# The stage between an expert-choice threshold search and the expert loop: reordered fetches, operands in PSUM, idle products

## The edit

In the search's end and in the stage up to the third pair of experts:

- The reciprocal of the softmax sums is taken after the search's end instead of ahead of its last counts, and the probabilities are multiplied on VectorE instead of GpSimd; `rsm`, `gate_scale` and a copy of the tiles' last counts (`tails`) lie in PSUM.
- The mask of chosen tokens is the difference of neighbouring counts instead of a comparison and a sum.
- VectorE does `columns(0, 0)` as soon as the gates are done, ahead of expert 1's ranks and of the next tiles.
- GpSimd fetches tokens ahead of the gates of experts 0 and 1, expert 3's tokens ahead of expert 4's ranks, and expert 4's and 5's tokens each ahead of a scatter-add; two waits for landings are added, one goes. VectorE's `find` calls move with them.
- TensorE does 30 products that nobody reads ahead of the gates' transposes, and 11 ahead of the first expert product instead of 3 and 5 around `columns`.

```diff
--- before.py
+++ after.py
@@ -46,6 +46,7 @@
 BASE = 3
 FIRST_W1, FIRST_W2, SECOND_W1 = 3, 8, 20
 FE = 2
+BEFORE_GATES, BEFORE_FIRST = 30, 11
 
 
 def search_views(tiles):
@@ -916,7 +917,7 @@
     G = pair("G", [P, GT], FP32)
     all_gates = sb("all_gates", [P, E, GT], FP32)
     out_row = sb("out_row", [P, E, GT], I32)
-    no_gate, gate_sum, gate_scale = (sb(n, [P, NT, 1], FP32) for n in ("no_gate", "gate_sum", "gate_scale"))
+    no_gate, gate_sum = (sb(n, [P, NT, 1], FP32) for n in ("no_gate", "gate_sum"))
     B2 = pair("B2", [P, D], FP32)
     II, IO = pair("II", [P, GT], I32), pair("IO", [P, GT], I32)
     GK = pair("GK", [P, GT], FP32)
@@ -945,7 +946,7 @@
 
 
     minus_half_e = sb("minus_half_e", [P, P], FP16)
-    mx, rsm = gate_total, no_gate
+    mx = gate_total
     junk = LP
     eq = Y0[:, :, :].rearrange("p g d -> p (g d)")
     gt = picked2[:, :, :, :].rearrange("p u r q -> p (u r q)")
@@ -964,6 +965,8 @@
     y_bank = bank[6:8]
     last_bank = [bank[0], bank[1], bank[6], bank[7]]
     cnt_bank, first_ends_bank = bank[2], bank[3]
+
+    tails, rsm, gate_scale = (cnt_bank[:, 64 * k:64 * (k + 1)].rearrange("p (t o) -> p t o", o=1) for k in range(1, 4))
     ends_bank, taken_bank, gates_bank = bank[4:6], bank[6:8], bank[6:8]
 
     step_dve, bit_ready = sem("step_dve"), sem("bit_ready")
@@ -1097,8 +1100,6 @@
         for k in range(KD):
             pool.tensor_tensor(W1_1[:, 1, k, :, :], W1[:, k, :].rearrange("p (f c) -> p f c", c=P),
                                W1_1[:, 0, k, :, :].bitcast(FP32), ALU.subtract).then_inc(w1l_ready, 1)
-        pool.wait_ge(rsm_ready, 1)
-        pool.tensor_tensor(probs[:, :, :], expl, rsm[:, :, :].to_broadcast([P, NT, E]), ALU.mult).then_inc(probs_ready, 1)
 
         pool.wait_ge(first_stored, 16 * FE)
         pool.wait_ge(row_ready, 1)
@@ -1118,27 +1119,30 @@
         landed(gathered[1], 1)
         ranks(1, 0)
         landed(ranked[0], 1)
+        gather(1, 0)
+        landed(gathered[0], 2)
         lookup(first_rows[0], slot_table, row_of[:, 0, :], first_gated[0])
         landed(first_gated[0], 1)
         lookup(first_rows[1], slot_table, row_of[:, 1, :], first_gated[1])
-        gather(1, 0)
-        landed(gathered[0], 2)
+        landed(first_gated[1], 1)
         ranks(1, 1)
         landed(ranked[1], 1)
+        gather(1, 1)
+        landed(gathered[1], 2)
         pool.wait_ge(slot_stored, 16 * NC)
         ranks(2, 0)
         landed(ranked[0], 2)
-        gather(1, 1)
-        landed(gathered[1], 2)
         ranks(2, 1)
+        landed(ranked[1], 2)
+        gather(2, 0)
+        landed(gathered[0], 3)
         add_up(0, 0, True)
         landed(added, 1)
-        gather(2, 0)
-        landed(gathered[0], 3)
         ranks(3, 0)
+        landed(ranked[0], 3)
+        gather(2, 1)
+        landed(gathered[1], 3)
         add_up(0, 1, False)
-        landed(added, 2)
-        gather(2, 1)
         with pool.Fori(2, E // 2 - 2) as i:
             ranks(i + 1, 1)
             add_up(i - 1, 0, False)
@@ -1204,8 +1208,6 @@
                 decide(turn, r)
         decide(0, 30, True)
         n[0] = BASE + 3 * 31
-        dve.wait_ge(sum_ready, 4)
-        dve.reciprocal(rsm[:, :, :], tree[3]).then_inc(rsm_ready, 1)
         thr = cand[:, :].bitcast(FP32)
         dve.tensor_scalar(gt, LT, thr, None, ALU.is_gt, ALU.add, accum_out=counts[:, 0:1]).then_inc(step_dve, 1)
         dve.tensor_scalar(eq, LT, thr, None, ALU.is_equal, ALU.add, accum_out=counts[:, 1:2]).then_inc(step_dve, 1)
@@ -1225,7 +1227,7 @@
 
             dve.tensor_tensor(spread[:, lo:hi, :, :],
                               ident[:, :].rearrange("p (c e o) -> p e c o", e=E, o=1)[:, lo:hi, :, :].to_broadcast([P, hi - lo, NC, TC]),
-                              prefix[:, P - 1:CT:P].rearrange("p (a b j) -> p a b j", a=1, b=1).to_broadcast([P, hi - lo, NC, TC]),
+                              tails[:, 0:TC, :].rearrange("p (a j) b -> p a b j", a=1).to_broadcast([P, hi - lo, NC, TC]),
                               ALU.mult).then_inc(spread_ready, 1)
 
         def ends_of(lo, hi, src):
@@ -1261,10 +1263,10 @@
             dve.wait_ge(gate_step, 3)
             dve.tensor_tensor(gate_sum[:, :, :], gate_total[:, :, :], no_gate[:, :, :], ALU.add).then_inc(gate_step, 1)
             dve.wait_ge(gate_step, 4)
-            dve.reciprocal(gate_scale[:, :, :], gate_sum[:, :, :]).then_inc(gate_step, 1)
+            dve.reciprocal(gate_scale, gate_sum[:, :, :]).then_inc(gate_step, 1)
             dve.wait_ge(gate_step, 5)
             dve.tensor_tensor(gates.rearrange("p j (c e) -> p c j e", e=E), probs[:, :, :].rearrange("p (c j) e -> p c j e", j=TC),
-                              gate_scale[:, :, :].rearrange("p (c j) o -> p c j o", j=TC).to_broadcast([P, NC, TC, E]),
+                              gate_scale.rearrange("p (c j) o -> p c j o", j=TC).to_broadcast([P, NC, TC, E]),
                               ALU.mult).then_inc(gates_ready, 1)
 
         def next_rows(e, u):
@@ -1393,27 +1395,33 @@
 
         dve.wait_ge(rank_consts, 5)
         dve.wait_ge(prefix_ready, 1)
+        then(dve.tensor_copy(tails[:, 0:TC, 0], prefix[:, P - 1:CT:P]))
         spread_of(0, 2)
         dve.wait_ge(ends_done, 1)
         ends_of(0, 2, first_ends_bank[:, 0:2 * NT])
         dve.wait_ge(ends_ready, 1)
         tiles(0)
-        then(dve.scalar_tensor_tensor(eq, eq_count, need[:, 4:5], eq, ALU.is_le, ALU.mult))
-        dve.tensor_tensor(chosen, gt, eq, ALU.add).then_inc(chosen_ready, 1)
+        then(dve.tensor_scalar(need[:, 6:7], need[:, 5:6], need[:, 4:5], None, ALU.min))
+        dve.tensor_tensor(chosen[:, 0:1], prefix[:, 0:1], need[:, 6:7], ALU.subtract)
+        dve.tensor_tensor(chosen[:, 1:CT], prefix[:, 1:CT], prefix[:, 0:CT - 1], ALU.subtract).then_inc(chosen_ready, 1)
         spread_of(2, E)
+        dve.wait_ge(sum_ready, 4)
+        dve.reciprocal(rsm, tree[3]).then_inc(rsm_ready, 1)
+        dve.wait_ge(rsm_ready, 1)
+        dve.tensor_tensor(probs[:, :, :], expl, rsm.to_broadcast([P, NT, E]), ALU.mult).then_inc(probs_ready, 1)
         find_first(0)
         gate_values()
         dve.wait_ge(ends_done, 2)
         ends_of(2, 8, ends_bank[0][:, 0:6 * NT])
         ends_of(8, 16, ends_bank[1][:, :])
+        dve.wait_ge(c_loaded, 32)
+        columns(0, 0)
+        find_first(1)
         dve.wait_ge(ends_ready, 3)
         tiles(1)
         dve.wait_ge(row_ready, 2)
         next_rows(0, 0)
         next_rows(1, 1)
-        dve.wait_ge(c_loaded, 32)
-        find_first(1)
-        columns(0, 0)
         dve.wait_ge(table_ready, 1)
         dve.sem_inc(y0_ready, 1)
         for f in range(KF):
@@ -1421,24 +1429,31 @@
                 tiles(2)
             if f == 5:
                 columns(0, 1)
+            if f == KF - 1:
+                find(1, 0, 0)
+                find(1, 0, 1)
             low(0, 0, f)
+        find(1, 0, 2)
+        find(1, 0, 3)
         for f in range(KF):
-            if f < GT:
-                find(1, 0, f)
             low(0, 1, f)
 
         split_1(2, 0)
         split_1(2, 1)
         columns(1, 0)
         pick_first(0)
+        contributions(0, 0, True)
+        split_2(1)
         pick_first(1)
         find_gates(1, 0)
+        for f in range(KF):
+            if f == GT:
+                for r in range(GT):
+                    find(1, 1, r)
+                find_gates(1, 1)
+            low(1, 0, f)
         for r in range(GT):
-            find(1, 1, r)
-        find_gates(1, 1)
-        contributions(0, 0, True)
-        split_2(1)
-        hidden(1, 0)
+            find(2, 0, r)
         tiles(3)
 
         split_1(3, 0)
@@ -1683,13 +1698,13 @@
                   start=True, stop=True)
         pe.matmul(ends_bank[1][:, :], ones16[:, :], spread[:, 8:16, :, :].rearrange("p e c j -> p (e c j)"),
                   start=True, stop=True).then_inc(ends_done, 1)
+        keep_clock(BEFORE_GATES)
         pe.wait_ge(gates_ready, 1)
         for j in range(TC):
             ins = pe.transpose(gates_bank[j // 4][:, P * (j % 4):P * (j % 4 + 1)], gates[:, j, :], ident[:, :])
         ins.then_inc(gates_t_done, 1)
-        keep_clock(3)
         columns(0, 0, True)
-        keep_clock(5)
+        keep_clock(BEFORE_FIRST)
         up(0, 0, range(5), True)
         columns(0, 1)
         up(0, 0, range(5, KF), True)
```

## What the kernel has to compute

```python
x = x + xattn(layernorm(x), ctx)                     # 32 x 256 tokens of 256
x = x + ffn(layernorm(x))

def ffn(x):                                          # n_tokens 8192, d 256, E 16, F 1024
    xn = xf / rms * norm_weight
    logits = xn @ router_weight.T + router_bias
    probs = softmax(logits)
    _, idx = top_k(logits.T, 512)                    # 512 tokens of each expert
    xe = xn[idx]
    h = gelu(einsum('ecd,efd->ecf', xe, fc1_weight) + fc1_bias[:, None, :])
    y = einsum('ecf,edf->ecd', h, fc2_weight) + fc2_bias[:, None, :]
    gates = take_along_axis(probs.T, idx, axis=1)
    output = zeros.at[flat_idx].add(y * gates)       # scatter-add over the experts
    gate_sums = zeros.at[flat_idx].add(gates)
    return where(gate_sums > 0, output / gate_sums, output)
```

## Baseline

| quantity | value |
|---|---|
| median of 3 runs | 1034.24 us (1031.43 to 1042.13) |
| profiled execution: time, span | 1031.64 us, 1029.9 us |
| busy in the span: PE, VectorE, GpSimd, ScalarE | 881.1, 771.2, 589.0, 523.4 us |
| mean granted TensorE clock | 0.934 |
| PE busy, granted clock, 597 to 620 us | 3.69 us of 23.00, 0.50 |
| the same, 620 to 640 us | 17.11 us of 20.00, 0.80 |
| the same, 640 to 660 us | 18.01 us of 20.00, 0.91 |
| the same, 690 to 720 us | 25.13 us of 30.00, 0.89 |
| the same, 720 to 760 us | 40.00 us of 40.00, 1.00 |

### Its profile

One profiled execution on the slowest core, in us unless ns is written; L12 is line 12 of the kernel. 1 busy time (PEld: TensorE's weight loads), 2 busy tenths in 40 slices (PEclk: granted clock), 3 DMA queues, 4 the chain that ended last, 5 costly groups with the idle time before them and its releaser, 6 DMA issues. The chain is left out here.

```text
span 1029.9 us, 20516 instructions
## 1 busy us (share of the span) xinstructions
PE 881.1 (86%) x6083; PEld 703.2 (68%) x6083; DVE 771.2 (75%) x1694; ACT 523.4 (51%) x953; POOL 589.0 (57%) x564
## 2 busy tenths in 40 slices
PE   3899999999999999999841117998999999999995
PEld 2556766676676667667540015887998888999985
DVE  4667878888888888888548876697778777787742
ACT  1445556556555655655416504454555556655531
POOL 3246556566665656666634245555788777766435
PEclk9989999999999999999975558998999999999998
DMA  4435655655555565555223014345666566665433
GB/s 148 156 132 184 218 192 179 227 181 200 199 205 200 182 227 181 200 200 209 104 91 114 22 29 147 114 148 145 157 168 168 159 178 171 158 155 132 124 67 41
DMA packets 110062, 159.95 MB, mean 155 GB/s; under 512 B 19380, under 2 KB 76980, under 8 KB 109896
## 3 DMA queue, kind: packets, MB, share of 16 engines
q1 hardware_dynamic: 94408, 133.78, 37.8%
q0 software_dynamic: 15616, 25.70, 11.8%
HBM read 66.55 MB, written 26.28 MB: 90 GB/s over the span
## 5 line engine op out<-in xcount | busy, mean ns | idle before, releaser
L557 DVE TENSOR_REDUCE NM<-bank 128x4 f32<-128x480 f32 x256 | 159.7, 656 | 52.6 <-PE bank L710 52.2
L396 ACT ACTIVATE PT<-bank 120x512 f32<-120x512 f32 x256 | 138.9, 595 | 64.5 <-PE bank L735 63.8
L337 POOL TENSOR_SCALAR XN<-X,mv,rstd 128x256 f32<-128x256 f32 x126 | 152.9, 1221 | 6.6 <-POOL rstd L332 5.8
L1622 PE MATMUL bank<-W2H,HH 128*128 128x256 f32 x512 | 146.6, 286 | 2.0 <-issue 2.0
L1623 PE MATMUL bank<-W2L,HH 128*128 128x256 f32 x512 | 145.2, 284 | 0.0
L1624 PE MATMUL bank<-W2H,HL 128*128 128x256 f32 x512 | 145.1, 283 | 0.0
L1076 POOL DMA_INDIRECT out_dram<-C,IO x60 | 110.3, 1839 | 52.1 <-issue 30.9
L1351 DVE TENSOR_TENSOR HL<-hf,HH 128x512 fp32r<-128x512 f32 x128 | 87.5, 691 | 51.0 <-ACT HH L1506 50.4
L510 DVE RECIPROCAL RR<-RC 128x256 f32<-128x256 f32 x64 | 111.3, 1741 | 10.3 <-DMA RC<-PVS 10.3
L710 PEld LDWEIGHTS bank<-KX,QX 128*128 128x128 f32 x512 | 71.9, 193 | 61.4 <-issue 29.3
L370 POOL TENSOR_TENSOR XB<-X,bp_sb 128x512 f32<-128x512 f32 x32 | 40.5, 1265 | 123.7 <-DVE X L568 123.7
(11 more groups left out here) (191 smaller groups left out, 1858.1 us busy)
## 6 DMA issues: line engine op xcount, KB each, us to landing
QX<-QH SPq DMA_DIRECT2D x64, 256.0 KB
W<-w1T_dram SPq DMA_DIRECT2D x16, 1024.0 KB, 5.4
W<-w2T_dram SPq DMA_DIRECT2D x16, 1024.0 KB
KX<-KH SPq DMA_DIRECT2D x64, 240.0 KB, 2.3
X<-x_dram SPq DMA_DIRECT2D x32, 256.0 KB, 2.7
QX<-QL SPq DMA_DIRECT2D x32, 256.0 KB
RC<-PVS SPq DMA_DIRECT2D x32, 256.0 KB, 2.4
OC<-PVS SPq DMA_DIRECT2D x32, 256.0 KB, 2.6
```

What stands on the lines that cost most here:

```text
L337: ins = pool.tensor_scalar(dst[:, t, :], src[:, t, :], mv[:, t, 0:1], rstd[:, t:t + 1], ALU.subtract, ALU.mult)
L396: act.activation(PT[u][0:M, HE * k:HE * (k + 1), :], score_bank(b, k // 2)[k % 2][0:M, :], ACT.Exp, scale=SCALE) \
L557: dve.tensor_reduce(NM[u][:, t, :].rearrange("p (f n e) -> p n e f", n=HN, e=HE)[:, n, :, :], smax_bank[q % 2][:, 0:4 * M].rearrange("p (e ...
L1622: pe.matmul(o, wh, xh, start=first, stop=False)
```

## Timing with the edit

Run time stayed within half a per cent, up by 0.42%.

The changed kernel takes 1039.68 us (median of 42 runs, 1035.06 to 1050.05); the kernel before, measured beside it, 1035.14 us (42 runs, 1030.63 to 1045.01). The ratio is 1.0042 with a 95% interval of 1.0023 to 1.0062: the change makes the kernel slower by 0.4%, a little, but clear of the noise. The profiled execution took 1035.85 us with a span of 1034.1 us, 4.2 us more than the 1029.9 us of before.

What follows compares the result with a forecast made beforehand. The prediction took TensorE to be held up by late tokens and operands until about 720 us, with GpSimd's fetch chain giving back most of the start; 1.5 + 2.5 - 7 = -3 from 1034.2 us, forecast 1028 us, range 1016 to 1036.

Steps and rivals of the forecast that it cites:

- the early start: Ahead of expert 0's first product: first product near 623.3 us instead of 628.44 us, at full clock, gaining 5 to 7 us.
- half clock: TensorE at expert 3's products, after an idle of about 9 us: some 2.5 us lost.
- the 1% either way: Whole kernel: time within 1% of the kernel before, chance 0.58.
- Its way to slower: Later fetch chain also starves expert 3's down product of columns and halves the clock twice: 1041 us.
- The step that failed: GpSimd's fetch chain, about 7 us a step: expert 3's tokens issued near 671 us, expert 4's ranks landed near 685 us.
- the term of 1.5 us: TensorE at expert 3's products: they start near 694.8 us instead of 693.3 us, 1.5 us later.
- later wait of 2 us: TensorE after the first product: a later idle of 2 us goes too.
- The sure gain: TensorE at expert 4's tokens: the 4.21 us wait and the next stretch at clock 0.50 go, 7 us gained.
- the remark that the chain might run shorter: GpSimd's fetch chain: if it runs some us shorter, as much more stays of the start's gain.

Runs made afterwards that it cites:

- the last kernel: The changed kernel without GpSimd's 13 landing waits and with VectorE's count of expert 4's ranks moved behind expert 3's columns: 1021.36 us, ratio 0.9894.

## Looking back

### Why the prediction was wrong

**The main cause.** With the new order GpSimd's chain of fetches is late when both expert 3's tokens and expert 4's ranks are needed: the later of these two steps is issued at 685.46 us instead of 678.75 us. In the changed kernel it is the ranks, now behind the tokens, 14.08 us later than before (685.46 instead of 671.38 us). VectorE stands idle for 10.61 us until they land, and what it does next (tile numbers of later experts, the split of expert 3's weights, expert 3's columns) comes too late: TensorE waits 7.07 us and starts expert 3's up product at 701.24 instead of 693.42 us. That eats the 3.8 to 5.7 us gained before. The new order of GpSimd and VectorE alone, put into the kernel before, took 1.0145 of the time before (interval 1.0056 to 1.0235); the new start alone (expert 0's columns at once, operands in PSUM, the shorter mask, the idle products) took 1.0019; both together, which is the change, 1.0042. Putting only expert 4's ranks ahead of expert 3's tokens again, in the changed kernel, was not seen to help: 1.0045. Behind it stands the bound of the whole stage: GpSimd's fetches form one chain, in which each step of four indirect DMAs waits until the step before has landed. With these landing waits left out and VectorE's count of expert 4's ranks moved behind expert 3's columns, the kernel took 0.9894.

**The mechanism was forecast, its size was not.** The prediction said that the early start would be given back to a chain of fetches, that expert 4's ranks would hold VectorE ahead of expert 3's columns, and that TensorE would then run at half clock for a stretch. All three are in the trace; the granted clock is 0.50 from 701 to 704 us. The prediction had 1028 us with a range of 1016 to 1036 us, and 1039.68 us was measured: the forecast gain is a loss, though within the 1% either way that it held likeliest. Its way to slower, 1041 us by a later chain that halves the clock twice, is close to what came: TensorE ran at 0.50 after its waits of 4.32 and 7.07 us. But it was expert 3's up product that starved of columns, and not its down product.

**The step that failed** is the length of the fetch chain up to expert 4's ranks. The prediction had expert 3's tokens issued near 671 us, expert 4's ranks landed near 685 us and so expert 3's products started near 694.8 us, 1.5 us later than before. Measured were 678.17, 692.0 and 701.24 us: the term of 1.5 us measured 7.82 us, so 6.3 us of the error lie here. The chain was taken as about 7 us a step. That was right for five of the seven steps from expert 1's tokens to expert 4's ranks (7.4, 6.7, 7.3, 7.3 and 7.3 us). The other two took 10.45 us (633.60 to 644.05 us) and 12.82 us (665.35 to 678.17 us), because their next fetch also needs VectorE, which had other work or waited itself, and one descriptor issue in the second took 2.42 us instead of 0.95 us. The trace of before already had such a step, from expert 3's ranks to expert 4's (662.22 to 671.38 us, 9.16 us, of it 4.46 us behind VectorE), which the prediction's list of steps passes over. Nor did the chain begin 1 us earlier: expert 1's tokens were issued at 626.19 us, 0.3 us later than before, because VectorE now makes expert 0's columns first.

**The start was nearly right.** Forecast was a first product near 623.3 us, a gain of 5 to 7 us with the clock; measured was 624.64 us and at full clock, 3.8 us earlier, with 5.66 us at expert 2's transposes. TensorE's later wait of 2 us for expert 1's columns, said to go too, stayed at 1.99 us. But with the start alone the kernel gained nothing: TensorE then waited 5.55 us for expert 2's tokens, which stood behind the gates of experts 0 and 1. With tokens fetched ahead of gates that wait is gone; the change needed both parts, and the second brought the loss.

**The rest of the sum.** The prediction added 1.5 us for the late columns and 2.5 us for half clock, took off 7 us for expert 4's tokens, and so had -3 us. The half clock cost about 1.2 us: from expert 3's up product to expert 4's transposes TensorE took 18.41 us, and 17.17 us before without its wait. The sure gain came: the wait of 4.21 us went, and the stretch from expert 4's to expert 5's transposes took 23.33 instead of 25.95 us, 6.8 us together. Then the changed kernel loses 2.0 us again (+2.23 to +4.27): TensorE waits 1.81 us for expert 6's tokens, issued from 760.98 us on, 11.4 us later than in the kernel before (749.61 us). This the prediction did not have. The sum then is 7.8 + 1.2 - 6.8 + 2.0 = +4.2 us in place of -3. And -3 us from 1034.2 us is 1031.2 us: the step from there to the 1028 us forecast rested only on the remark that the chain might run shorter, and it ran longer.

**What the landing waits do.** The kernel before has them too (10 in this stage, the changed kernel 13: four come and one goes; the description of the change counted two that come). From 630 to 735 us they cost GpSimd 24.0 us of idle time before and 24.9 us after, summed over what ended its waits, so it is not their total that changed. The runs fit that they are why a change of order only moves the wait: letting VectorE count expert 4's ranks later made TensorE wait 9.58 and 6.35 us for the tokens of experts 5 and 6 instead, at 1.0114. Only without the waits (0.9979) did that move pay (0.9894). The Trainium skill bears on what such a wait costs: its page "DMA: Bandwidth & Descriptors", in "Anatomy of one DMA — SWDGE (gpsimd) path", gives about 2 us of fixed cost per DMA, most of it the receipt of the write, and its rules for kernel authors say to wait on a DMA's semaphore late. The trace agrees: GpSimd's ten waits from 640 to 740 us that a landing ended took 2.01 to 3.19 us in the changed kernel, but for one of 4.84 us.

**Left open.** The 41 idle products were not tried by themselves. That the first product runs at full clock is seen; what it would cost to leave them out is not measured. GpSimd's new order and VectorE's were not tried apart. Nor were the landing waits left out of the kernel before, so how much of the last kernel's gain needs the change at all isn't known. A gain of 3 to 4 us from putting expert 4's ranks first again is within the interval of that run (1.0002 to 1.0088). Why the count of ranks moved alone came out above the changed kernel (1.0114 against 1.0042) is only partly shown: its trace has two long waits in place of one, and slower landings (4.44 instead of 3.10 us behind the first scatter-add, 5.42 instead of 3.19 us behind expert 5's tokens), but the intervals of the two ratios overlap.

### What to carry to other kernels

When an engine is starved by a chain of fetches on another, write the chain down step by step, with what each step also needs from a third engine; here swaps within the chain moved the wait and did not remove it, and a mean step length hid the two steps that mattered. Price a reordering by the item that moves back, here the ranks 14 us later, as much as by the one that moves forward. Look first for waits in the chain that protect no data: leaving them out was worth 0.6%, and a move of four small steps that had not paid before then gave 0.85% more. The waits that do protect data stayed; each scatter-add, for one, still waits for the one before it.

### What the runs showed of the hardware

An indirect DMA's issue on GpSimd took mostly 0.94 to 0.97 us for a fetch. It was stretched where it began while VectorE was inside a tensor-tensor operation with both inputs in SBUF, and then ended about 0.8 us after that operation. Before, one took 2.30 us beside the spread of the counts and one 1.97 us beside the product that makes the gates (timeline before, GpSimd and VectorE):

```profile
606.09 1.69 DVE L1226 TENSOR_TENSOR spread<-ident,ranked 128x896 f16<-128x896 f32 x1
606.33 2.30 POOL L1053 DMA_INDIRECT FR<-first_ranks,row_of  x1 [0.30 <-issue]
...
618.01 1.22 DVE L1266 TENSOR_TENSOR C<-probs,gate_scale 128x1024 f32<-128x1024 f32 x1
618.08 1.97 POOL L1053 DMA_INDIRECT XG<-xn_table,II  x1 [0.30 <-issue]
```

In the changed kernel the same product reads `gate_scale` from PSUM, and the fetch beside it took 0.95 us. The split of W2, both inputs in SBUF, still stretches one to 2.42 us, but not the one that began ahead of it, at 665.35 us (timeline after, GpSimd and VectorE):

```profile
616.81 1.22 DVE L1268 TENSOR_TENSOR C<-probs,bank 128x1024 f32<-128x1024 f32 x1
616.86 0.95 POOL L1056 DMA_INDIRECT XG<-xn_table,II  x1 [0.30 <-issue]
...
665.35 0.97 POOL L1056 DMA_INDIRECT rows<-slot_table,RI  x1 [2.58 <-DMA ranked<-slot_table,row_of]
665.95 2.28 DVE L1336 TENSOR_TENSOR W2L<-W,W2H 128x2048 fp32r<-128x2048 f32 x1
666.63 2.42 POOL L1056 DMA_INDIRECT rows<-slot_table,RI  x1 [0.30 <-issue]
```

The Trainium skill's page "SBUF — State Buffer", in "Who interferes with whom", says that a VectorE instruction with two SBUF inputs contends with a GpSimd instruction that reads SBUF; these rows agree, with an indirect DMA's issue as the other party.

The idle products (30 ahead of the gates' transposes) did not hold the clock over the transposes of expert 0's tokens. The granted clock was 1.00 in their stretch from 610 to 615 us; TensorE then waited 3.27 us for the gates, transposed them (1.12 us for eight), and ran the next eight transposes at 0.50 (1.97 us). It was back at 1.00 for the first expert product (windows of the changed kernel):

```profile
610.00:615.00 5.00, 4.81 (x23) 1.00 0.17 48
...
619.60:621.40 1.80, 1.75 (x8) 0.50 0.22 71
...
624.60:628.00 3.40, 3.36 (x14) 1.00 0.70 177
```
